# Thirteen steps instead of nine for the routing of the sparse tokens in a macaron FFN block

**Trace summary.** The page is one execution under the profiler, slowest core; times in us unless marked ns, Lnnn a source line. Parts: engine busy times, 40 slices in busy tenths (PEclk is TensorE's granted clock), DMA queues, the critical chain, the costliest instruction groups (busy, mean ns, idle before and its releaser), DMA issues. The chain is left out here.

```text
span 2277.1 us, 45061 instructions
## 1 busy us (share of the span) xinstructions
PE 2013.2 (88%) x15568; PEld 1334.1 (59%) x15568; DVE 1643.9 (72%) x3717; ACT 1182.1 (52%) x2232; POOL 792.1 (35%) x645
## 2 busy tenths in 40 slices
PE   6989998889997885798998998856999999889998
PEld 3646565555564553577777777644565665555655
DVE  6786676667883774788888888846677666666885
ACT  3443235553322774788888888832342334554322
POOL 3435750006650442222222332212132762003761
PEclk9999999999998997899999999978999999999999
DMA  5551117982214345111111111033110105994220
GB/s 176 199 185 58 59 43 175 214 197 60 62 48 146 141 164 183 34 43 42 44 44 51 42 42 33 13 112 145 40 45 33 57 31 108 213 216 114 59 61 25
DMA packets 249554, 213.82 MB, mean 94 GB/s; under 512 B 154252, under 2 KB 213204, under 8 KB 249392
## 3 DMA queue, kind: packets, MB, share of 16 engines
q1 hardware_dynamic: 226352, 173.82, 27.2%
q0 software_dynamic: 18432, 21.07, 3.2%
q10 hardware_dynamic: 4608, 16.78, 1.8%
HBM read 93.99 MB, written 113.34 MB: 91 GB/s over the span
## 5 line engine op out<-in xcount | busy, mean ns | idle before, releaser
L829 PE MATMUL ffn_gu<-ffn_x_hi,w_cut 128*128 128x512 bf16 x1920 | 616.9, 383 | 5.5 <-ACT ffn_sg L651 3.1
L651 ACT ACTIVATE ffn_sg<-ffn_gu 128x512 f32<-128x512 f32 x240 | 143.0, 596 | 543.0 <-PE ffn_gu L829 542.9
L1872 ACT ACTIVATE scan_arena<-scan_ps 128x512 bf16<-128x512 f32 (+4 forms) x640 | 329.3, 579 | 77.6 <-PE scan_ps L1942 49.9
L829 PE MATMUL ffn_gu<-ffn_x_lo,w_cut 128*128 128x512 bf16 x960 | 368.2, 384 | 0.0
L567 POOL DMA_INDIRECT ffn_arena<-ys,ffn_r_idx x192 | 206.3, 1075 | 456.3 <-DMA ys<-ffn_slot_temps 365.4
L867 PE MATMUL ffn_out<-w_cut,ffn_h_hi 128*128 128x256 bf16 x1920 | 329.0, 274 | 17.3 <-DVE ffn_h_lo L1174 16.7
L1159 DVE TENSOR_TENSOR ffn_su<-ffn_sg,ffn_gu 128x512 f32<-128x512 f32 x240 | 164.7, 686 | 216.4 <-PE ffn_gu L829 208.2
L829 PEld LDWEIGHTS ffn_gu<-ffn_x_hi,w_cut 128*128 128x128 bf16 x1920 | 190.8, 99 | 213.2 <-issue 13.2
L867 PE MATMUL ffn_out<-w_cut,ffn_h_lo 128*128 128x256 bf16 x960 | 262.6, 274 | 0.0
L1942 PE MATMUL scan_ps<-scan_arena 128*128 128x128 bf16 x2688 | 238.8, 220 | 13.5 <-ACT scan_arena L1872 9.5
L559 POOL DMA_INDIRECT xs<-ffn_arena,ffn_r_idx x192 | 197.8, 1030 | 129.7 <-issue 85.3
(11 more groups left out here) (260 smaller groups left out, 3825.8 us busy)
## 6 DMA issues: line engine op xcount, KB each, us to landing
ys<-ffn_slot_temps SPq DMA_DIRECT2D x128, 256.0 KB, 3.1
xs<-ffn_arena ACTq DMA_DIRECT2D x32, 512.0 KB, 2.7
cols<-qkv_cols SPq DMA_DIRECT2D x8, 1536.0 KB, 5.4
ffn_slot_temps<-ffn_w_dram SPq DMA_DIRECT2D x12, 768.0 KB, 4.5
rows<-qkv_rows SPq DMA_DIRECT2D x8, 1036.0 KB, 8.5
scan_rows<-rows SPq DMA_DIRECT2D x32, 259.0 KB, 2.8
scan_cols<-cols SPq DMA_DIRECT2D x32, 256.0 KB, 2.6
ffn_slot_temps<-down_s_dram SPq DMA_DIRECT2D x16, 384.0 KB, 3.4
```

What stands on the lines that cost most here:

```text
L651: nc.scalar.activation(sg[:, f % 2, :], g_ps[f % 2][:, :], ACT.Silu)\
L829: ins = nc.tensor.matmul(out[:, :], w(v, f, a, kk), xp[:, b.j, kk, :], start=(kk == 0 and n == 0), stop=(kk == KK - 1 and n == 2))
L1872: return nc.scalar.activation(out, in_, ACT.Copy, scale=scale)
```

**Timings so far.**

| | before |
|---|---|
| median of 3 runs | 2280.74 us (2279.87 to 2281.36) |
| time of the profiled execution | 2278.9 us |
| its span | 2277.1 us |
| PE busy | 2013.2 us (88%) |
| DVE busy | 1643.9 us (72%) |
| ACT busy | 1182.1 us (52%) |
| POOL busy | 792.1 us (35%) |

**Task.**

```python
def _L0_ffn_ref(hidden_states, gate_weight, gate_up_proj, down_proj):
    x = hidden_states.reshape(-1, H)
    probs = softmax(x @ gate_weight.T)                      # 32 experts
    top_vals, top_idx = jax.lax.top_k(probs, 8)
    renorm = top_vals / sum(top_vals)
    cum = jnp.cumsum(renorm, axis=-1)
    num_keep = min(sum(cum < 0.8) + 1, 8)
    rw = top_vals where rank < num_keep, else 0
    rw = rw / sum(rw)
    combine = sum_k one_hot(top_idx_k) * rw_k
    out = sum_e (silu(x @ w_g[e].T) * (x @ w_u[e].T)) @ w_d[e].T * combine[:, e]

x = x + 0.5 * _L0_ffn_ref(_layernorm(x), ...)
x = x + _L0_attn_ref(_layernorm(x), ...)                    # a scan over chunks of 64 tokens
x = x + 0.5 * _L0_ffn_ref(_layernorm(x), ...)
```

**Change tried.** The routing functions are cut into smaller ones and the table `AT` spreads them over steps 0 to 12 of the second dense block, with the weights behind step 14; before, they stood behind steps 0 to 8. TensorE's part of the routing (`rank`, `bases`, `table`) goes from steps 5 to 7 to steps 9 to 11. The moments of the third dense block go from step 9 to step 8, its normalization from 12 to 13, its turn on TensorE from 13 to 15 and the rest of its gate two steps later. GpSimd takes that block's root ahead of the scatter instead of after its first round.

```diff
--- before.py
+++ after.py
@@ -372,7 +372,7 @@
         NAMES_AT = 4
 
         SPARSE_AT = (3, 7, 11)
-        DENSE_AT = (None, 15, 13, 9, 9)
+        DENSE_AT = (None, 15, 15, 9, 9)
         DOWN_AT = 19 if first else 15
 
         def low_on_pool(i, f):
@@ -598,11 +598,12 @@
                         for kk in range(KK):
                             if f == DENSE_AT[1] + 1 + kk:
                                 x_low(dense_preps[1], kk)
+            root(dense_preps[2])
             pool.wait_ge(idx_ready, 1)
             pool.wait_ge(zeroed, 16 * NZERO)
             for k in range(RT):
                 scatter(k)
-                for i, a in ((2, 0), (3, 6)):
+                for i, a in ((2, -1), (3, 6)):
                     if k == a:
                         root(dense_preps[i])
                     if k == a + 2:
@@ -706,7 +707,7 @@
                             if nxt == 1:
                                 route_exps()
                             exps(p.dense)
-                        if f == (22, 21, 23, 23)[nxt - 1]:
+                        if f == (22, 23, 23, 23)[nxt - 1]:
                             comb_turned(p.dense)
                 high(b, FT - 1)
 
@@ -940,7 +941,7 @@
                     if n >= LAG_OUT:
                         pair_out(n - LAG_OUT, experts.pop(n - LAG_OUT))
 
-            ROUTE_AT = {5: rank, 6: bases, 7: table}
+            ROUTE_AT = {9: rank, 10: bases, 11: table}
 
             def dense(i):
                 b, nxt = blocks[i], blocks[i + 1] if i + 1 < NB else None
@@ -970,7 +971,7 @@
                             turn_half(p, 1)
                         if f == at + 2 * gap + gap - 1:
                             logits(p)
-                        if f == (22, 21, 23, 23)[i]:
+                        if f == (22, 23, 23, 23)[i]:
                             turn_comb(nxt)
                 if straight_on:
                     experts_in(nxt, 0)
@@ -1102,16 +1103,41 @@
                 own.link(V.tensor_tensor(r_probs[:, :, 0:EXPERTS], r_z[:, :, :], bcast(r_tot[:, :], EXPERTS),
                                          ALU.mult))
                 own.done(V.memset(pad[:, :], 0.0))
-                for tt in range(RT):
+
+            def route_best(half):
+                for tt in range(half * RT // 2, (half + 1) * RT // 2):
                     own.done(V.max(r_vals[:, tt, :], r_probs[:, tt, 0:EXPERTS]))
                 own.settle()
 
+            def route_shares():
+                over_total(r_tot[:, :], r_vals[:, :, :])
+                own.link(V.tensor_tensor(r_cum_a[:, :, 4:], r_vals[:, :, :], bcast(r_tot[:, :], TOPK), ALU.mult))
+
             def route_choose():
-                chosen_of(r_vals, r_tot, r_cum_a, r_cum_b, r_keep, r_kept)
-
-            def route_match():
-                matched(RT, r_want, r_keep, r_kept, r_tot, r_rest, r_probs, s.comb)
+                for src_, dst_, d in ((r_cum_a, r_cum_b, 1), (r_cum_b, r_cum_a, 2), (r_cum_a, r_cum_b, 4)):
+                    own.link(V.tensor_tensor(dst_[:, :, 4:], src_[:, :, 4:], src_[:, :, 4 - d:4 + TOPK - d],
+                                             ALU.add))
+                own.link(V.tensor_scalar(r_keep[:, :, :], r_cum_b[:, :, 3:3 + TOPK], THRESHOLD, None, ALU.is_lt))
+                own.link(V.tensor_tensor(r_kept[:, :, :], r_vals[:, :, :], r_keep[:, :, :], ALU.mult))
+
+            def route_want():
+                own.link(V.tensor_scalar(r_want[:, :, :], r_keep[:, :, :], -1.0, None, ALU.add))
+                own.link(V.tensor_tensor(r_want[:, :, :], r_kept[:, :, :], r_want[:, :, :], ALU.add))
+                own.done(V.tensor_reduce(r_tot[:, :], r_kept[:, :, :], AX.X, ALU.add))
+
+            def route_match(half):
+                for tt in range(half * RT // 2, (half + 1) * RT // 2):
+                    own.done(V.match_replace(r_rest[:, tt, :], r_want[:, tt, :], r_probs[:, tt, :], 0.0))
+                own.settle()
+
+            def route_chosen():
+                over(r_tot[:, :])
+                own.link(V.tensor_tensor(s.comb[:, :, :], r_probs[:, :, 0:EXPERTS], r_rest[:, :, 0:EXPERTS],
+                                         ALU.subtract))
                 V.tensor_scalar(chosen[:, :, :], s.comb[:, :, :], 0.0, None, ALU.is_gt).then_inc(chosen_ready, 1)
+
+            def route_weights():
+                dve.wait_ge(chosen_ready, 1)
                 own.link(V.tensor_scalar(r_tot[:, :], r_tot[:, :], 0.5, None, ALU.mult))
                 own.link(V.tensor_tensor(s.comb[:, :, :], s.comb[:, :, :], bcast(r_tot[:, :], EXPERTS), ALU.mult))
 
@@ -1132,12 +1158,17 @@
                 V.tensor_tensor(s.key[:, :, :], rank_, base[:, :].unsqueeze(1).to_broadcast([P, RT, EXPERTS]),
                                 ALU.add).then_inc(rank_read, 1)
 
-            def route_slots():
-                dve.wait_ge(rank_read, 1)
-                own.link(V.tensor_tensor(s.key[:, :, :], s.key[:, :, :], chosen[:, :, :], ALU.mult))
-                for tt in range(RT):
+            def route_slots(half):
+                if half == 0:
+                    dve.wait_ge(rank_read, 1)
+                    own.link(V.tensor_tensor(s.key[:, :, :], s.key[:, :, :], chosen[:, :, :], ALU.mult))
+                for tt in range(half * RT // 2, (half + 1) * RT // 2):
                     own.done(V.max(s.slots[:, tt, :], s.key[:, tt, :]))
                 own.settle()
+                if half == 1:
+                    route_indices()
+
+            def route_indices():
                 own.link(V.tensor_scalar(absent[:, :, :], s.slots[:, :, :], 0.0, NOWHERE, ALU.is_equal, ALU.mult))
                 V.scalar_tensor_tensor(s.idx[:, :, :], s.slots[:, :, :], -1.0, absent[:, :, :],
                                        ALU.add, ALU.add).then_inc(idx_ready, 1)
@@ -1278,10 +1309,12 @@
                  12: [(moments, p1)], 13: [(less_max, s2)], 14: [(normalize, p1)], 17: [(less_max, p1)],
                  18: [(probabilities, p1)], 19: [(choose, p1)], 20: [(combine_weights, p1)],
                  21: [(cut_weights, p1)]},
-                {0: [(route_probabilities,)], 2: [(route_choose,)], 3: [(route_match,)], 5: [(route_tiles,)],
-                 6: [(route_keys,)], 7: [(route_slots,)], 8: [(route_table,)], 9: [(moments, p2)],
-                 12: [(normalize, p2)], 15: [(less_max, p2)], 16: [(probabilities, p2)], 17: [(choose, p2)],
-                 18: [(combine_weights, p2)], 19: [(cut_weights, p2)]},
+                {0: [(route_probabilities,)], 1: [(route_best, 0)], 2: [(route_best, 1)], 3: [(route_shares,)],
+                 4: [(route_choose,), (route_want,)], 5: [(route_match, 0)], 6: [(route_match, 1)],
+                 7: [(route_chosen,)], 8: [(moments, p2)], 9: [(route_tiles,)], 10: [(route_keys,)],
+                 11: [(route_slots, 0)], 12: [(route_slots, 1), (route_table,)], 13: [(normalize, p2)],
+                 14: [(route_weights,)], 17: [(less_max, p2)], 18: [(probabilities, p2)], 19: [(choose, p2)],
+                 20: [(combine_weights, p2)], 21: [(cut_weights, p2)]},
                 {3: [(moments, p3)], 8: [(normalize, p3)], 15: [(less_max, p3)], 17: [(probabilities, p3)],
                  18: [(choose, p3)], 20: [(combine_weights, p3)], 22: [(cut_weights, p3)],
                  9: [(weight_of, 0)], 10: [(weight_of, 1)], 11: [(weight_of, 2)], 12: [(weight_of, 3)],
```

**Estimate beforehand.** TensorE bounds the dense blocks; its waits for late `low` can be won. 2.35 + 1.6 us in the first phase and 1.3 + about 0.8 in the second, about 6, less 0.5 for collisions, gave 2275.3 us (2271.5 to 2279.0).

**After the run.**

| | before | after |
|---|---|---|
| median, 20 runs each | 2280.47 us (2278.62 to 2283.19) | 2275.55 us (2272.96 to 2279.62) |
| time of the profiled execution | 2278.9 us | 2278.05 us |
| its span | 2277.1 us | 2276.3 us |

A forecast was written before the change was run, and what follows sets the result against it.

The forecast's parts named there:

- Split of choice and matching: Second dense block, behind step 3: matching and choice split over four steps, so the first phase's 2.35 us wait goes.
- Maxima away from step 0: Twelve maxima, 1.2 us, leave step 0: second phase's 2.17 us wait falls to about 0.9, first phase gains little.
- The clock: Lower clock after TensorE's waits in the second dense block: most of 1.6 us won in first phase, about 0.8 in second.
- 0.5 us for collisions: Taken off the gain for new collisions, since the third block's preparation stands closer to the block's end.
- the first phase's term: First FFN phase, second dense block: 2.35 us of wait behind step 3 plus 1.6 us of clock.
- The feared later scatter: Scatter's seventh round holds fourth block's root past 283.90 if a tenth slower: about 5 us stop per phase, 2285 us.

**Why the prediction was right.**

**The main cause.** The kernel became 4.9 us faster (2280.47 to 2275.55 us) because TensorE, which bounds the dense blocks, no longer waits so long for `low` (the operation on VectorE that TensorE's way down needs) behind long pieces of routing. Its waits in the second dense block of both FFN phases fell from 7.4 us (2.64 and 2.35 us behind steps 0 and 3 in the first phase, 2.17 and 0.24 in the second) to 3.63 us (2.63 and 1.00, both behind step 0), and one stretch of lower clock behind such a wait went. With the late moves (ranks, slots, third block's preparation) kept and the early pieces (maxima, choice, matching) put back, the kernel took 2281.3 us, no faster than before the change; with only the maxima put back 2278.5 us; with choice and matching put back, and all twelve maxima behind step 1, 2284.3 us. So the whole gain needs both early splits, and the later place of ranks, slots and preparation wins nothing by itself.

**Split of choice and matching: right, and for more than was counted.** The prediction gave it the 2.35 us of the first phase, and they went. In the second phase it left that piece out, because TensorE waited there only 0.24 us. With choice and matching put back 2.31 us of wait came there and a lower clock. Two waits in a row do not add: the first one, and the slow stretch after it, hold TensorE up and so hide what the second piece costs. The reason given for the 2.35 us, long pieces of routing, leaves out GpSimd: ahead of that wait an operation of the choice on only 128x12 elements took 1.66 us instead of 0.17, and ended just after GpSimd's next operation (157.98 and 157.94 us). After the change the same operation took 0.17 us again. How much of the 2.35 us was this and how much the long piece, no run separates.

**Maxima away from step 0: right in both phases.** The prediction said 2.17 us would become about 0.9 in the second phase, and that little would go in the first, since `low` there also waits for GpSimd's operation. Measured were 1.00 us, and 2.63 us where 2.64 us had been. That GpSimd holds `low` was argued before; it is shown by the kernel whose GpSimd operation was moved away: `low` fell from 2.32 to 0.69 us, the wait from 2.63 to 1.00 us, and the stage (the second and third dense block) from 199.49 us at full clock to 197.86 us. That kernel took 2273.1 us, against 2275.6 us with the change alone in other runs, but the intervals of the two ratios to before touch (0.9957 to 0.9980, and 0.9973 to 0.9986), so its gain is read from the stage. The Trainium skill's page "SBUF — State Buffer", section "Who interferes with whom", says that a VectorE instruction with two SBUF inputs contends with a GpSimd instruction that reads SBUF. The trace agrees: `low` reads two SBUF tiles and was held for 1.6 us.

**The clock: its shares are not settled.** The prediction expected most of 1.6 us in the first phase and 0.8 us in the second. In the second the whole stretch went (0.66 over 5 us before, 1.00 over the same 5 us after, so 34% of 5 us, or 1.7 us). In the first nothing was won in the profiled execution: the lower clock moved from behind the vanished wait to behind the one that stayed. But before the change no lower clock had followed that wait, and in the traces of four of the experiments' kernels, with the same 2.63 or 2.64 us, the mean clock over the 5 us behind it was 1.00 too. So in this stage the clock's part differs from execution to execution. The Trainium skill's page "TensorE: Matmul & The Clock Gate", section "What's actually happening", says that idleness throttles the array's clock to half and activity releases it; the traces agree in that each such stretch in the second dense block follows a wait of TensorE.

**The sum: near the mark, in part by luck.** Forecast were 2275.3 us, measured 2275.55; whether the gain is over 0.2%, to which the forecast gave 0.57, stays open (0.14 to 0.27%). The forecast was 3.95 us in the first phase and 2.1 us in the second, less 0.5 us for collisions, 5.55 us in all. The stage shows 2.29 and 3.28 us, 5.57 us in all. That the two agree so closely is luck: the first phase fell 1.66 us short by the clock, the second came 1.18 us over, for the most part by 0.9 us of clock and the 0.24 us behind step 3, and the 0.5 us was not needed. Where the clock stayed up, the first phase's term held in size: with the same wait behind step 0 and none behind step 3, its stage took 199.49 us both in the kernel with the maxima put back and in the one whose GpSimd's cut left out step 0, 3.97 us less than the 203.46 us before. Such an execution of the change would save 7.25 us in the stage (an estimate, 3.97 + 3.28), more than the measured 4.9 us (3.2 to 6.2); where the rest goes is the open question below.

**The feared later scatter: it did not bite.** The prediction feared that indices some 15 us later would hold up the fourth block's root on GpSimd. The scatter starts 18.4 us later (204.63 against 186.27 us), 15.2 us of it within the block. The root runs at 278.60 instead of 266.42 us, but ends 5.2 us before VectorE wants it, in the second phase too. The 0.5 us taken off for new collisions was not needed either: with the change TensorE's timeline shows no new wait between the second block's step 1 and the end of the third block's steps.

**What stays open.** The profiled execution of the changed kernel spent 3.2 us more in the first dense block, which the change does not touch. About 2 us of it is lower clock (an estimate: from 20 to 60 us of the span the mean granted clock was 0.91, against 0.96 before the change, 5% of 40 us). In the other kernels that block ended 0.7 to 2.1 us later than in the one trace of before. One trace of before is too few to say whether that is chance; it was not tried.

**What to carry to other kernels.**

Where a fast engine runs ahead of a slower helper with a small slack per step, cut the helper's extra work into pieces no longer than that slack, and cut all of them: a long piece left behind can cost more than it did, as soon as an earlier wait no longer hides it. A wait that does not shrink when the work ahead of it shrinks may have a second cause ending at the same moment; look for an instruction that takes longer than its own kind, and for what runs beside it on another engine. When a profiled execution disagrees with the median, compare the stage of the change and not the span.

**What the runs showed of the hardware.**

An operation on VectorE with two inputs in SBUF took 2.32 us instead of 0.69 us while GpSimd ran a 2.12 us operation on SBUF that had begun 0.35 us earlier, and it ended 0.55 us after GpSimd's. Two inputs are not the only case: before the change an operation with one small SBUF input (128x12) took 1.66 us instead of 0.17 us beside such an operation, and ended 0.04 us after it. An operation on VectorE with one input in PSUM took its usual 0.69 us meanwhile (at 151.78 us before the change). The time that an operation was held stands in its own duration and not as idle time. A wait of 2.63 us was followed by a mean clock of 0.66 over 5 us in one execution, and waits of 2.63 or 2.64 us at the same place by 1.00 in five others.
